# Attention probabilities turned by VectorE in 32 by 32 blocks and regrouped through memory, in place of TensorE transposes

## The chip, the cores and the metric

The kernel runs on one core of a Trainium2 chip. The metric is the time of one execution on the device, in microseconds (us), as the median of several executions. A profile is one execution taken by the hardware profiler; its span runs from the first to the last instruction. The engines are PE (TensorE: matmuls; PEld is its weight load, which overlaps), DVE (VectorE), ACT (ScalarE), POOL (GpSimd) and SP (SyncE, which here only issues DMAs). Each engine takes its instructions in program order and waits at a semaphore in place: whatever is queued behind the waiting instruction waits too.

## The reference, cut

```python
def block(x, ctx, g_xattn, g_ffn, ...):                 # x (4, 512, 1024), ctx (4, 64, 1024)
    x = x + tanh(g_xattn) * attention(layernorm(x), ctx, ctx, Wq, Wk, Wv, Wd)
    x = x + tanh(g_ffn) * quantised_ffn(layernorm(x), ...)
    return x

def attention(q, k, v, Wq, Wk, Wv, Wd):                 # 32 heads, 8 key heads, 128 per head
    queries, keys, values = rope(q @ Wq.T), rope(k @ Wk.T), v @ Wv.T
    scores = einsum('bhqd,bhkd->bhqk', queries, keys) * 128 ** -0.5      # 512 rows x 64 keys
    attn = softmax(where(causal, scores, finfo.min))
    return einsum('bhqk,bhkd->bhqd', attn, values) @ Wd.T
```

The probabilities of a head are (512 query rows) x (64 keys). They come out of the softmax with query rows on the partitions, and the product with the values needs keys on the partitions, so each tile has to be turned.

## The kernel before

Products are made in three f32r matmuls (a value is split into a rounded high part, made by ACT, and a remainder, made by DVE or POOL): high x high, low x high, high x low. After the keys and values (the first 100 us) come two halves of two batches each, and after them the feed-forward part (from about 1400 us).

A half has 32 **units** (`UNITS`): a pair of query heads of one batch. Four units (two pairs x two batches, `UPG`) make a **group**, one key head, 8 groups a half. While TensorE makes the queries of unit u it also does the score of unit u-1, and for the group before it the products `values` (the value head times Wd, 8 per group, `vw`) and `outputs` (probabilities times `vw`, 16 per group, added to `acc` by DVE's `add`). The order is written out by hand in each engine's `slot(half, u)`, by `kind` = u % 4; `filled` says that there is a group before, so it holds for 28 of the 32 units of a half, and for 7 kinds 0.

On TensorE a slot is eight parts of the queries (`queries(unit, 0..7)`, 6 matmuls of 512 columns each: parts 0 to 3 in one PSUM bank, 4 to 7 in another), one `score` (16 entries in the profile, 128 columns each), one `turn_probs`, and some `outputs` (6 matmuls each) and `values` (3 matmuls each). `turn_probs(unit - 2)` turns the 128x512 tile `prob` with four 128x128 transposes into a PSUM bank. ACT's `copy_probs` copies that bank to `pt_hi`, DVE's `lower_probs` makes `pt_lo`, and `outputs` reads both. `outputs(gg - 1, 0)` in kind 0 is the first to need the probabilities of the last kind 2; `outputs(gg - 1, 8)` in kind 2 needs those of kind 3.

DVE makes the softmax in two steps: `softmax_a` masks, takes the greatest and subtracts into `prob`; ACT's `exponential` follows; `softmax_b` sums and scales `prob` (signals `p_done`). The rotation of the queries is `turn_first` (signals `ropea_done`, frees the first query bank), `turn_second` (`ropeb_done`, frees the second) and an addition on POOL (`rope_done`), on which the score waits.

SP holds all loads of this part in one queue: `load_wq` (four DMAs of 256 KB in runs of 256 bytes, at each even slot, once `q_done` says that the unit before is finished), `load_wd` (256 KB, one for each `values`, into a ring of three, once the `values` that read the slot is done), `load_k`, `load_v`. In slot order: kind 0 has load_wq, a wd, load_k, a wd, load_v; kind 2 load_wq and two wd; kind 3 four wd, of which the last waits for `values(gg, 5)`, close to the slot's end.

## Time and profile before

| | us |
|---|---|
| median of 3 runs (1577.19 to 1580.86) | 1579.97 |
| the profiled execution | 1578.66 |
| its span | 1576.8 |
| PE busy | 1488.0 |
| DVE busy | 991.6 |
| ACT busy | 537.3 |
| POOL busy | 624.8 |

The profiled execution is 1.86 us longer than its span (what lies around it) and 1.3 us shorter than the median. Busy shares are averages over stages: the two halves of attention lie between about 110 and 1400 us. In all views L is the line of the kernel before, and a matmul's duration in the timeline includes its passage through the array, so that consecutive ones overlap; the distance between starts is the pace.

### The profile page before, as it was taken

What the parts mean: (1) busy time and instruction counts of PE and PEld (TensorE: products, weight loads), DVE (VectorE), ACT (ScalarE), POOL (GpSimd) and SP (SyncE); (2) the same over time, 40 slices, a digit from 0 to 9 for tenths busy, and PEclk for the clock granted to TensorE, in tenths of its full rate; (3) what the DMA queues carried; (4) which work ended last, traced back from release to release, by engine and by line L of the source; (5) the groups of instructions that cost most, each with busy time, mean ns of one, the idle gap of its engine ahead of it and who ended that gap; (6) DMA issues with size and microseconds to landing.
All of it is one profiled execution on the core that took longest, in us unless ns stands there. A gap on an engine that the chain in (4) does not pass through costs nothing.

```text
span 1576.8 us, 19235 instructions
## 1 busy us (share of the span) xinstructions
PE 1488.0 (94%) x7488; PEld 1221.0 (77%) x7488; DVE 991.6 (63%) x1536; ACT 537.3 (34%) x829; POOL 624.8 (40%) x403
## 2 busy tenths in 40 slices
PE   6789999999999999998898999999999999966996
PEld 6678888888888888877777888888888888854553
DVE  4846565656565656565565656565656565668995
ACT  4314141414132313144232313231313232317884
POOL 2525343333333333330434333333333334114996
PEclk9889999999999999999999999999999999998999
DMA  9524222222222222227142212122222221192553
GB/s 307 183 60 97 55 74 56 74 56 74 56 74 56 69 60 64 66 62 240 28 164 58 74 42 74 42 69 48 62 52 59 54 57 38 43 277 87 194 180 141
DMA packets 192842, 142.92 MB, mean 91 GB/s; under 512 B 147184, under 2 KB 161520, under 8 KB 192368
## 3 DMA queue, kind: packets, MB, share of 16 engines
q1 hardware_dynamic: 192320, 138.54, 30.8%
q0 software_dynamic: 432, 3.15, 1.0%
q8 instruction: 60, 0.98, 0.3%
q14 instruction: 30, 0.25, 0.1%
HBM read 124.88 MB, written 19.92 MB: 92 GB/s over the span
## 4 chain that ended last, share of the span: by engine, by line
PE 81%; DVE 7%; ACT 3%; POOL 3%; DMA 2%; SPq 2%; issue 1%; POOLq 0%; ACTq 0%; DVEq 0%
PE psum L498 17%; PE psum L500 16%; PE psum L499 16%; PE psum L552 7%; PE psum L587 7%; PE psum L589 7%; PE psum L588 7%; POOL go L1165 2%; PE psum L561 2%; SPq L321 1%; DVE stat L1237 1%; DVE sc L1531 1%; ACT xg L1035 1%; DMA wv_raw<-in_wv_t 1%; ACT xu L1036 1%
## 5 line engine op out<-in xcount | busy, mean ns | idle before, releaser
L498 PE MATMUL psum<-xt_hi,wq_hi 128*128 128x512 f32 x1024 | 407.9, 398 | 17.4 <-DVE rot L1289 9.7
L500 PE MATMUL psum<-xt_hi,wq_lo 128*128 128x512 f32 x1024 | 401.7, 392 | 0.0
L499 PE MATMUL psum<-xt_lo,wq_hi 128*128 128x512 f32 x1024 | 401.5, 392 | 0.0
L1097 POOL TENSOR_TENSOR rot<-rot 128x1024 f32<-128x1024 f32 x64 | 153.6, 2400 | 464.4 <-DVE rot L1297 462.5
L1345 DVE TENSOR_TENSOR acc<-psum,acc 128x512 f32<-128x512 f32 x256 | 176.0, 689 | 164.3 <-PE psum L589 162.2
L1069 POOL TENSOR_TENSOR wd_lo<-wd_raw,wd_hi 128x512 fp32r<-128x512 f32 x128 | 164.4, 1291 | 230.7 <-ACT wd_hi L842 230.7
L498 PEld LDWEIGHTS psum<-xt_hi,wq_hi 128*128 128x128 f32 x1024 | 194.1, 190 | 57.4 <-DVE xt_lo L1193 7.9
L1193 DVE TENSOR_TENSOR vw_lo<-psum,vw_hi 64x512 fp32r<-64x512 f32 x256 | 176.2, 689 | 82.3 <-ACT vw_hi L878 76.4
L500 PEld LDWEIGHTS psum<-xt_hi,wq_lo 128*128 128x128 f32 x1024 | 194.0, 189 | 41.5
L499 PEld LDWEIGHTS psum<-xt_lo,wq_hi 128*128 128x128 f32 x1024 | 194.4, 190 | 38.7
L878 ACT ACTIVATE vw_hi<-psum 64x512 fp32r<-64x512 f32 x256 | 151.6, 592 | 211.6 <-PE psum L500 208.4
L1069 POOL TENSOR_TENSOR wq_lo<-wq_raw,wq_hi 128x512 fp32r<-128x512 f32 x128 | 163.8, 1297 | 145.0 <-ACT wq_hi L837 144.9
L587 PE MATMUL psum<-vw_hi,pt_hi 128*128 128x512 f32 x512 | 206.7, 404 | 6.5 <-DVE pt_lo L1193 4.3
L589 PE MATMUL psum<-vw_hi,pt_lo 128*128 128x512 f32 x512 | 200.5, 392 | 0.0
L588 PE MATMUL psum<-vw_lo,pt_hi 128*128 128x512 f32 x512 | 200.4, 391 | 0.0
L867 ACT ACTIVATE pt_hi<-psum 128x512 fp32r<-128x512 f32 x64 | 38.3, 598 | 303.3 <-PE psum L561 303.3
L882 ACT ACTIVATE prob<-prob 128x512 f32<-128x512 f32 x64 | 40.3, 630 | 284.6 <-DVE prob L1312 284.6
L552 PEld LDWEIGHTS psum<-kblk,rot 128*128 128x128 f32 x1024 | 125.8, 194 | 10.3 <-issue 5.2
L1304 DVE TENSOR_TENSOR psum<-psum,cst 128x128 f32<-128x128 f32 x64 | 19.2, 300 | 179.8 <-PE psum L552 179.8
L552 PE MATMUL psum<-kblk,rot 128*128 128x128 f32 x1024 | 126.4, 277 | 4.4 <-POOL rot L1097 4.4
L587 PEld LDWEIGHTS psum<-vw_hi,pt_hi 128*128 128x128 f32 x512 | 96.8, 189 | 28.2 <-DVE pt_lo L1193 5.6
L589 PEld LDWEIGHTS psum<-vw_hi,pt_lo 128*128 128x128 f32 x512 | 96.5, 189 | 20.6
(128 smaller groups left out, 1965.6 us busy)
## 6 DMA issues: line engine op xcount, KB each, us to landing
wq_raw<-in_wq_t SPq DMA_DIRECT2D x128, 256.0 KB, 4.5
wd_raw<-in_wd_t SPq DMA_DIRECT2D x128, 256.0 KB, 3.0
acc<-in_x SPq DMA_DIRECT2D x16, 512.0 KB, 9.5
x_scratch<-acc SPq DMA_DIRECT2D x16, 512.0 KB, 6.9
xa<-x_scratch SPq DMA_DIRECT2D x16, 512.0 KB, 3.3
xb<-x_scratch SPq DMA_DIRECT2D x16, 512.0 KB, 4.3
xn<-in_x SPq DMA_DIRECT2D x10, 512.0 KB, 4.7
wk_raw<-in_wk_t SPq DMA_DIRECT2D x4, 1024.0 KB, 9.1
```

Of the source, the lines that this page charges most:

```text
L498: pe.matmul(dst, a_hi, b_hi, start=start, stop=False)
L499: pe.matmul(dst, a_hi, b_lo, start=False, stop=False)
L500: return pe.matmul(dst, a_lo, b_hi, start=False, stop=stop)
L552: ins = pe.matmul(scores[:, t * P:(t + 1) * P], rot[:, 0, j, t * P:(t + 1) * P], kblk[:, j, 2 * b:2 * b + 2, :].rearrange("p a k -> p (a k ...
L587: pe.matmul(dst, p_hi, vw_hi[:, p, b, cols], start=(p == 0), stop=False)
L588: pe.matmul(dst, p_hi, vw_lo[:, p, b, cols], start=False, stop=False)
L589: ins = pe.matmul(dst, p_lo, vw_hi[:, p, b, cols], start=False, stop=(p == 1))
L878: act.activation(vw_hi[rows, p, bl, cols], bank(V_BANK + i % 2)[rows, :], ACT.Copy).then_inc(vw_hi_done, 1)
L1069: pool.tensor_tensor(dst, full, hi.bitcast(F32), ALU.subtract).then_inc(done, 1)
L1097: pool.tensor_tensor(rot[:, 0, :, :], rot[:, 0, :, :], rot[:, 1, :, :], ALU.add).then_inc(rope_done, 1)
L1193: dve.tensor_tensor(dst, full, hi.bitcast(F32), ALU.subtract).then_inc(done, 1)
L1345: dve.tensor_tensor(acc[:, tile, cols], bank(O_BANK + c % 2), acc[:, tile, cols], ALU.add).then_inc(o_done, 1)
```

## The change

The four TensorE transposes of a unit are dropped for units 0 to 29 of each half (`moved`), 60 of 64. For these, DVE's `softmax_b` gets one more instruction, a transpose of `prob` in place in blocks of 32 by 32 (signals `turned_done`). SP gets `move_probs(unit - 1)` at the end of a slot's list: it waits for the transpose, stores `prob` (256 KB, 2 KB a partition) to a new scratch tensor in memory, waits until that has landed (`p_out`), waits until the tile `pt_raw` is free, and issues four loads of 64 KB each, one for each 32 keys, which gather runs of 32 floats (128 bytes) into 32 partitions of `pt_raw`. ACT and DVE then split `pt_raw` in place of the PSUM bank. `pt_raw` takes over the memory of `kv_b`, which is free by then.

The new tile has the four 32-blocks of keys on partitions 32c to 32c+31, with the rows in the order t, a, i, which is the order that `outputs` reads.

Around it the order changes: in kind 0 the score stands ahead of `outputs(gg - 1, 0)` on TensorE; ACT's `copy_probs` goes behind the copy of value 6 and a split of wd (kind 0) or behind the two splits of wq (kinds 1 and 2); DVE's `lower_probs` goes behind `lower_values(gg - 1, 6)` (kind 0) or behind `turn_first` (kinds 1 and 2), and DVE's `softmax_a` goes ahead of `add(gg - 1, 0)`. `softmax_a` of the next unit, which overwrites `prob`, waits for the store in place of the TensorE transposes. In kind 3 ACT and DVE keep their order.

SP, from the four wd of kind 3 into kind 0, before:

```order
L327 DMA wd_raw<-in_wd_t 128x512 [waits vw_ps] x6
L321 DMA wq_raw<-in_wq_t 128x8x64 [waits q_done]
L321 DMA wq_raw<-in_wq_t 128x8x64 x3
L327 DMA wd_raw<-in_wd_t 128x512 [waits vw_ps]
L379 DMA kblk<-k_scratch 64x2x64 [waits s_done]
```

The same place after the change:

```order
L344 DMA wd_raw<-in_wd_t 128x512 [waits vw_ps] x4
L423 DMA p_scratch<-prob 128x512 [waits turned_done]
L429 DMA pt_raw<-p_scratch 32x16x32 [waits pt_lo_done,p_out]
L429 DMA pt_raw<-p_scratch 32x16x32 x3
L338 DMA wq_raw<-in_wq_t 128x8x64 [waits q_done]
L338 DMA wq_raw<-in_wq_t 128x8x64 x3
L344 DMA wd_raw<-in_wd_t 128x512 [waits vw_ps]
L396 DMA kblk<-k_scratch 64x2x64 [waits s_done]
```

A store with its wait and four loads now stand between the last wd of kind 3 and the loads of wq.

ACT in kind 0 of a filled group, before:

```order
L867 ACTIVATE pt_hi<-psum 128x512 [waits o_ps,pt_ps]
L878 ACTIVATE vw_hi<-psum 64x512 [waits o_ps,vw_ps]
L878 ACTIVATE vw_hi<-psum 64x512
L842 ACTIVATE wd_hi<-wd_raw 128x512 [waits wd_in0]
L837 ACTIVATE wq_hi<-wq_raw 128x512 [waits wq_in1] x2
L842 ACTIVATE wd_hi<-wd_raw 128x512 [waits wd_in1]
L878 ACTIVATE vw_hi<-psum 64x512 [waits o_ps,vw_ps]
L878 ACTIVATE vw_hi<-psum 64x512
L882 ACTIVATE prob<-prob 128x512 [waits sub_done]
```

The same after the change:

```order
L910 ACTIVATE vw_hi<-psum 64x512 [waits o_ps,vw_ps]
L910 ACTIVATE vw_hi<-psum 64x512
L869 ACTIVATE wd_hi<-wd_raw 128x512 [waits wd_in0]
L899 ACTIVATE pt_hi<-pt_raw 128x512 [waits pt_in1,o_ps]
L864 ACTIVATE wq_hi<-wq_raw 128x512 [waits wq_in1] x2
L869 ACTIVATE wd_hi<-wd_raw 128x512 [waits wd_in1]
L910 ACTIVATE vw_hi<-psum 64x512 [waits o_ps,vw_ps]
L910 ACTIVATE vw_hi<-psum 64x512
L914 ACTIVATE prob<-prob 128x512 [waits sub_done]
```

The copy of the probabilities stands behind value 6 and one wd, and takes its data from DMAs; the copy of value 7 (the second pair of `vw_hi`) still stands behind the two pieces of wq.

DVE from the end of kind 3 (row scaling of `prob`) to the end of kind 0, after the change:

```order
L1357 TENSOR_TENSOR prob<-prob,red 128x512 [waits share_done]
L1362 STREAM_TRANSPOSE prob<-prob 128x512 [waits p_done]
L1225 TENSOR_TENSOR vw_lo<-psum,vw_hi 64x512 [waits vw_hi_done] x2
L1329 TENSOR_TENSOR rot<-psum,cst 128x1024 [waits rope_done,q_done]
L1225 TENSOR_TENSOR vw_lo<-psum,vw_hi 64x512 [waits vw_hi_done] x2
L1225 TENSOR_TENSOR pt_lo<-pt_raw,pt_hi 128x512 [waits pt_hi_done]
L1336 TENSOR_TENSOR psum<-psum,cst 128x128 [waits s_done]
L1340 TENSOR_REDUCE red<-psum 128x8 [waits mask_done]
L1346 TENSOR_TENSOR prob<-psum,red 128x512 [waits p_out,max_done]
L1384 TENSOR_TENSOR acc<-psum,acc 128x512 [waits o_ps]
L1225 TENSOR_TENSOR vw_lo<-psum,vw_hi 64x512 [waits vw_hi_done] x2
L1321 TENSOR_TENSOR rot<-psum,cst 128x1024 [waits s_done,qa_done]
```

The transpose stands directly behind the scaling, so all that followed it follows one instruction later. The core of the diff:

```diff
+    p_dram = nc.dram_tensor("p_scratch", (2, 4, 32, BT, 4, 32), F32, kind="Internal").ap()
...
+        def moved(unit):
+            return unit % UNITS < UNITS - 2
...
+            def move_probs(unit):
+                n = moves(unit)
+                sp.wait_ge(turned_done, n)
+                sp.dma_start(p_dram[n % 2, :, :, :, :, :].rearrange("a q t c i -> (a q) (t c i)"),
+                             prob[:, :, :].rearrange("p s k -> p (s k)")).then_inc(p_out, 16)
+                sp.wait_ge(p_out, 16 * n)
+                if unit:
+                    sp.wait_ge(pt_lo_done, unit)
+                for c in range(4):
+                    sp.dma_start(pt_raw[32 * c:32 * c + 32, :, :, :],
+                                 p_dram[n % 2, :, :, :, c, :].rearrange("a q t i -> q t a i")).then_inc(pt_in[n % 2], 16)
...
+                    if u >= 1 and moved(unit - 1):
+                        move_probs(unit - 1)
...
                 if kind == 0:
-                    if filled:
-                        turn_probs(unit - 2)
...
                     queries(unit, 2)
                     if filled:
-                        outputs(gg - 1, 0)
+                        score(unit - 1)
...
                     queries(unit, 3)
                     if filled:
-                        score(unit - 1)
+                        outputs(gg - 1, 0)
                         values(gg - 1, 7)
...
+                if moved(unit):
+                    blocks = prob[:, :, :].rearrange("p s (m k) -> p s m k", k=32)
+                    dve.wait_ge(p_done, unit + 1)
+                    dve.transpose(blocks, blocks).then_inc(turned_done, 1)
```

## Rows read from the trace of the kernel before

**Rows 1.** The page: span, busy us (share of the span) and instructions.
```profile
span 1576.8 us, 19235 instructions
PE 1488.0 (94%) x7488; PEld 1221.0 (77%) x7488; DVE 991.6 (63%) x1536; ACT 537.3 (34%) x829; POOL 624.8 (40%) x403
```

**Rows 2.** Busy time by stretch: each engine's us (instructions), clock, DMA share, GB/s.
```profile
400.00:600.00 200.00, 200.00 (x983) 168.51 (x982) 118.88 (x182) 51.66 (x90) 72.01 (x48) 1.00 0.25 61
```

**Rows 3.** Timeline of PE: start us, us, what. 23 matmuls left out of one run.
```profile
499.77 0.39 PE L500 MATMUL psum<-xt_hi,wq_lo 128*128 128x512 f32 x1
...
505.21 0.39 PE L500 MATMUL psum<-xt_hi,wq_lo 128*128 128x512 f32 x1
505.44 0.60 PE L561 MATMUL psum<-cst,prob 128*128 128x128 f32 x4
...
506.11 0.39 PE L588 MATMUL psum<-vw_lo,pt_hi 128*128 128x512 f32 x1
```

**Rows 4.** The chain of waits from 400 to 600 us: start us, us, what.
```profile
505.60 0.44 PE psum L561 x4
514.23 1.78 PE psum L552 x16
```

**Rows 5.** Timeline, all engines but PE: end of a kind 3, and kind 0.
```profile
544.19 0.33 SPq L327 DMA_DIRECT2D wd_raw<-in_wd_t  x1
...
544.32 0.69 DVE L1323 TENSOR_TENSOR prob<-prob,red 128x512 f32<-128x512 f32 x1
545.04 1.41 DVE L1193 TENSOR_TENSOR vw_lo<-psum,vw_hi 64x512 fp32r<-64x512 f32 x2
545.55 3.12 SPq L321 DMA_DIRECT2D wq_raw<-in_wq_t  x4
546.38 1.21 DVE L1297 TENSOR_TENSOR rot<-psum,cst 128x1024 f32<-128x1024 f32 x1
547.36 0.60 ACT L867 ACTIVATE pt_hi<-psum 128x512 fp32r<-128x512 f32 x1 [1.95 <-PE psum L561]
547.66 2.40 POOL L1097 TENSOR_TENSOR rot<-rot 128x1024 f32<-128x1024 f32 x1 [8.41 <-DVE rot L1297]
547.99 0.69 DVE L1193 TENSOR_TENSOR pt_lo<-psum,pt_hi 128x512 fp32r<-128x512 f32 x1 [0.41 <-ACT pt_hi L867]
...
552.70 1.15 ACT L837 ACTIVATE wq_hi<-wq_raw 128x512 fp32r<-128x512 f32 x2 [1.40 <-DMA wq_raw<-in_wq_t]
...
553.75 0.61 ACT L842 ACTIVATE wd_hi<-wd_raw 128x512 fp32r<-128x512 f32 x1
...
557.08 1.41 DVE L1193 TENSOR_TENSOR vw_lo<-psum,vw_hi 64x512 fp32r<-64x512 f32 x2
...
560.75 0.69 DVE L1323 TENSOR_TENSOR prob<-prob,red 128x512 f32<-128x512 f32 x1
```

**Rows 6.** The page, DMA issues: count, KB each, median us to landing.
```profile
wq_raw<-in_wq_t SPq DMA_DIRECT2D x128, 256.0 KB, 4.5
...
out_x<-res SPq DMA_DIRECT2D x8, 512.0 KB, 2.9
...
kblk<-k_scratch SPq DMA_DIRECT2D x64, 32.0 KB, 2.1
...
k_scratch<-kv_stage SPq DMA_DIRECT2D x2, 256.0 KB, 4.0
```

**Rows 7.** SP's line of the key loads: an issue's duration, ns min/median/max.
```profile
L379 SPq DMA_DIRECT2D kblk<-k_scratch x64: 468/607/1343, 81.4 to 1309.4; - x64
```

**Rows 8.** SP's line of the wq loads: issue, ns min/median/max; landing, us.
```profile
L321 SPq DMA_DIRECT2D wq_raw<-in_wq_t x128: 545/721/7254, 31.4 to 1300.0; - x128
...
DMA to landing us min/median/max: 3.4/4.5/12.3
```

**Rows 9.** DMA from 500 to 515 us, 40 slices of 0.375 us: one load of wq.
```profile
GB/s 0 0 0 0 0 0 44 0 0 0 0 0 0 0 0 68 185 285 279 264 249 219 223 218 191 215 231 150 18 0 0 0 0 0 0 0 0 0 0 0
DMA packets 4161, 1.07 MB, mean 71 GB/s; under 512 B 4160, under 2 KB 4160, under 8 KB 4160
```

More of the change, by code:

```diff
@@ L161, in gated_block @@
             acc = sb(s, "acc", [HTILES, DIM], F32)
-            kv_b = sb(s, "kv_b", [2 * KVC], F32)
+            with ExitStack() as over:
+                kv_b = sb(over, "kv_b", [2 * KVC], F32)
+            pt_raw = sb(s, "pt_raw", [BT, 4, 32], F32)
         with ExitStack() as s:
@@ L221, in gated_block @@
         pt_ps, pt_hi_done, pt_lo_done = sem("pt_ps"), sem("pt_hi_done"), sem("pt_lo_done")
+        turned_done, p_out = sem("turned_done"), sem("p_out")
+        pt_in = [sem("pt_in0"), sem("pt_in1")]
         vw_ps, vw_hi_done, vw_lo_done = sem("vw_ps"), sem("vw_hi_done"), sem("vw_lo_done")
@@ L279, in kv_bank, with moves, turns @@
             return bank(S_BANK + b % 2)
+        def moved(unit):
+            return unit % UNITS < UNITS - 2
+        def moves(unit):
+            return unit + 1 - 2 * (unit // UNITS)
+        def turns(unit):
+            return unit % UNITS - (UNITS - 2) + 1 + 2 * (unit // UNITS)
         def there(n):
@@ L557, in turn_probs @@
                 pe.wait_ge(p_done, unit + 1)
-                if unit:
+                if turns(unit) > 1:
                     pe.wait_ge(pt_lo_done, unit)
@@ L625, in slot @@
                     if filled:
-                        turn_probs(unit - 2)
                         outputs(gg - 1, 3)
@@ L644, in slot @@
                 if kind == 2:
-                    turn_probs(unit - 2)
                     if filled:
@@ L676, in slot @@
                         outputs(gg - 1, 15)
-                    turn_probs(unit - 2)
                     queries(unit, 3)
@@ L863, in copy_probs @@
                 p, b, gg = (unit // HB) % 2, unit % HB, unit // UPG
-                act.wait_ge(pt_ps, unit + 1)
                 if gg >= 1:
                     act.wait_ge(o_ps, (gg - 1) * OPG + (b + 1) * 2 * BT)
-                act.activation(pt_hi[:, p, b, :], p_turned, ACT.Copy).then_inc(pt_hi_done, 1)
+                if moved(unit):
+                    act.wait_ge(pt_in[moves(unit) % 2], 64 * ((moves(unit) + 1) // 2))
+                    src = pt_raw[:, :, :, :].rearrange("p t a i -> p (t a i)")
+                else:
+                    act.wait_ge(pt_ps, turns(unit))
+                    src = p_turned
+                act.activation(pt_hi[:, p, b, :], src, ACT.Copy).then_inc(pt_hi_done, 1)
             def copy_values(gg, i):
@@ L908, in slot @@
                 if kind == 1:
+                    next_wq(unit, 2)
+                    next_wq(unit, 3)
                     if filled:
                         copy_probs(unit - 2)
-                    next_wq(unit, 2)
-                    next_wq(unit, 3)
                     if unit > 1:
@@ L1309, in softmax_a @@
                 dve.wait_ge(max_done, unit + 1)
-                if unit:
-                    dve.wait_ge(pt_ps, unit)
+                if unit and moved(unit - 1):
+                    dve.wait_ge(p_out, 16 * moves(unit - 1))
+                elif unit:
+                    dve.wait_ge(pt_ps, turns(unit - 1))
                 dve.tensor_tensor(prob[:, :, :], view, red[:, 0, :].unsqueeze(2).broadcast_to([P, 2 * BT, KEYS]),
@@ L1328, in lower_probs @@
                 dve.wait_ge(pt_hi_done, unit + 1)
-                lower(pt_lo[:, p, b, :], p_turned, pt_hi[:, p, b, :], pt_lo_done)
+                src = pt_raw[:, :, :, :].rearrange("p t a i -> p (t a i)") if moved(unit) else p_turned
+                lower(pt_lo[:, p, b, :], src, pt_hi[:, p, b, :], pt_lo_done)
             def lower_values(gg, i):
@@ L1357, in slot @@
                         turn_second(unit - 1)
+                        lower_values(gg - 1, 6)
                         lower_probs(unit - 2)
-                        lower_values(gg - 1, 6)
+                        softmax_a(unit - 1)
                         add(gg - 1, 0)
-                        softmax_a(unit - 1)
                         lower_values(gg - 1, 7)
@@ L1375, in slot @@
                     if filled:
-                        lower_probs(unit - 2)
                         add(gg - 1, 3)
@@ L1381, in slot @@
                     if filled:
+                        lower_probs(unit - 2)
                         add(gg - 1, 5)
@@ L1391, in slot @@
                     turn_second(unit - 1)
-                    lower_probs(unit - 2)
                     if filled:
@@ L1398, in slot @@
                     turn_first(unit)
+                    lower_probs(unit - 2)
                     if filled:
```

5 lines of the change are left out of this document (3 added, 2 removed).

## The prediction

> **What bounds the kernel now.** I read the page first, then the busy time by stretch, then TensorE's timeline and the chain of waits inside one stretch, then the timeline of the other engines around one boundary of groups, and last the DMA rows. The page says that TensorE is busy for 94% of the span [rows 1], and the stretch from 400 to 600 us says more: 200.00 of 200 us at clock 1.00, which is the 2.4 GHz level, with VectorE at 118.9 and ScalarE at 51.7 [rows 2]. So in steady attention nothing but TensorE's own work sets the pace. An instruction taken from TensorE is worth its full time, until something that it hid comes late. The run of 512-column matmuls gives the pace: 24 steps from 499.77 to 505.21, 0.227 us each [rows 3]. So a part of the queries, and an `outputs`, takes 1.36 us, a `values` 0.68, and a score 1.78 [rows 4].
>
> **What is removed.** Four transposes stand between a start at 505.44 and the second matmul behind them at 506.11 [rows 3]; without them that would be one step, so they cost 0.67 - 0.23 = 0.44 us, and the chain puts the same 0.44 on them [rows 4]. 60 units x 0.44 = **26.4 us**, all of it on TensorE's path. Nothing hides it, so the largest gain is 1578.7 - 26.4 = 1552.3, made against the profiled execution (1578.66), which is 1.3 below the median.
>
> The Trainium skill ("VectorE: DVE Perf Modes", The three transpose paths) prices a 128x128 transpose at 390 ns on TensorE. By that figure the gain would be 60 x 4 x 0.39 = 94 us; the row shows 0.11 each in a pipeline, and the sum goes by the row.
>
> **What is added: where it could come late.** VectorE's transpose of 128x512 has no row. Every f32 operation of 128x512 there takes 0.69 us, and one of 128x1024 takes 1.21 [rows 5]; since each element is read and written once I take 0.69, keep 1.21 as the upper end and 0.52 (the difference of the two, which leaves out their fixed part) as the lower. VectorE has room for it over a group (about 80 us), so what counts is the chain through memory. In kinds 1 and 2 the probabilities of the unit before arrive with much to spare: the ones that land in kind 1 are first read in kind 2 (`outputs(8)`), and those of kinds 0 and 1 wait for kind 2's. The tight place is kind 2's probabilities, which are made at the end of kind 3 and read by `outputs(gg - 1, 0)` in the middle of kind 0, in 14 filled kinds 0.
>
> I count from the start of kind 0 (`q_done`, before: the wq issue at 545.55 [rows 5]). The scaling of `prob` ends at 544.32 + 0.69 = 545.01, that is -0.54, and with the transpose after it `turned_done` comes at -0.54 + 0.03 + 0.69 = +0.18. SP has issued its last wd by then (544.19 [rows 5]). The store of 256 KB: 2.1 (32 KB) and 4.0 (a store of just this shape, but amid the loads of the start) are the ends, and a store of 512 KB in a calmer stretch lands in 2.9 [rows 6]; I take 2.6, so `p_out` comes at +2.8. Four issues, 0.65 each (medians 0.61 and 0.72 for patterns with several strides [rows 7, 8]), end at +5.4. The last starts at +4.75 and lands 2.6 later (2.1 for 128 small runs [rows 6], 3.4 at least for 1,024 [rows 8], here 512): **+7.35**. ScalarE copies, VectorE follows 0.63 behind and takes 0.69 [rows 5]: `pt_lo` at **+8.7**.
>
> TensorE would reach `outputs(0)` after four parts of queries, one `values` and the score: 4 x 1.36 + 0.68 + 1.78 = **+7.9**. So it waits about 0.8. Inside this the score itself waits a little: `turn_second` starts behind the transpose, at 0.83 + 0.03 + 0.69 = +1.55, and POOL's sum ends 1.28 + 2.40 later [rows 5], +5.2, against an unhindered +4.8; that wait is covered by the one for `outputs(0)`, as the order puts the score ahead.
>
> The second thread is what stands behind `move_probs` on SP: the four loads of wq, which used to go out at 0 and were used at 552.70, 7.15 later [rows 5]. Now they go out at +5.4 and are there at +12.55. On ScalarE they hold the copy of value 7, which starts 1.05 + 0.61 = 1.67 after them (552.70, 553.75 [rows 5]); VectorE's `lower_values(7)` 0.63 later; from its start to the end of the row scaling it takes 557.08 to 561.44, 4.36 [rows 5]; then comes the transpose, 0.72, and `add(1)`, 0.69. Sum: 12.55 + 1.67 + 0.63 + 4.36 + 0.72 + 0.69 = **+20.6**. `outputs(3)`, the second piece of work in kind 1, waits for `add(1)`: unhindered it would start after 8 parts of queries, 3 `outputs`, 2 `values`, one score and one part more, 18.1 + 1.4 = +19.5. That is 1.1 to 1.2 late, and it contains the 0.8 from above. After it kind 1 has slack: its own probabilities (kind 3's) are turned about 1 us into the slot and land at +9 of it, ahead of `lower_probs` behind `turn_first` at about +13; the sum for its score needs +6, and the score stands at +8.2. In kinds 2 and 3 wq and wd come 2 to 3 us later than before, and are still there before they are used. So the loss is **14 x 1.2 = 16.8 us** and the forecast 1578.7 - 26.4 + 16.8 = **1569**.
>
> Both ends of that loss. With the lower values throughout (transpose 0.52, store 2.1, issues 0.47 [rows 7], last landing 2.1) the wq thread ends at about +19.2 and `pt_lo` at about +7.1: no wait, 1552. With the upper (store 4.0, issues 0.72, landing 3.4) wq's thread is 2.9 late and `pt_lo` 3.2: 14 x 3.2 = 45, 1597. The break-even wait is 26.4 / 14 = 1.9 us a group, only 0.7 above what I take.
>
> **Rival A: the cover holds.** All of the chain is hidden and 26.4 us come off: 1552, range to 1558. For it: every duration that I took lies above a measured lower end. Against it: it needs nearly all of them at that end at once.
>
> **Rival B: slower, the short runs.** The loads come in 2,048 runs of 128 bytes. A load of wq moves 4,096 runs of 256 bytes in about 4.5 us (twelve slices between 185 and 285 GB/s [rows 9]), 1.1 ns a run over all queues; at that pace 2,048 runs take 2.25 us, less than the four issues. If a run of 128 bytes costs twice one of 256, they take 4.5: the last lands 1.9 later, wq's runs queue behind them, the wait per group is 1.2 + 1.9 = 3.1, and the result is 1578.7 - 26.4 + 43 = 1596. It decides from the point where short runs need more than about 1.5 times the time of the longer (0.7 us beyond what I take). The Trainium skill ("DMA: Bandwidth & Descriptors", Specifications) speaks for this rival: transfers of under 512 bytes are done as a read, a change and a write. Against it stands that runs of 256 bytes already fall under that rule, and still run at 185 to 285 GB/s [rows 9].
>
> **Rival C: slower, the transpose is long.** If VectorE turns at half its pace, 1.21 us [rows 5], the delay enters twice, ahead of the store and ahead of `add(1)`: the wait is 1.2 + 1.04 = 2.25 a group, 31.5 us in all, and the result 1584. The Trainium skill (same page and section as above) gives 311 ns for 128x128 on VectorE, four of which would be 1.24 us. No run shown here has such an instruction.
>
> **Rival D: near no change.** The chain is 0.5 to 0.9 us longer than I take it, by a store of 3.3 for instance, and 14 waits of 1.7 to 2.1 eat the gain: 1575.5 to 1582.
>
> **How the numbers follow.** 0.2% is 3.2 us, about what a measurement of this kernel can tell from no change. My own forecast (1558 to 1575.5, likeliest 1569) gets 0.40; A 0.15; D 0.17; B 0.18; C and longer chains of other kinds 0.10. Faster is 0.40 + 0.15 = 0.55, same 0.17, slower 0.28. The likeliest case's own range is 1558 to 1575; the range that should hold 8 times in 10 takes in A and B: 1553 to 1598.
>
> **What the profile after would show.** TensorE's transposes of `prob` at 16 in place of 256; VectorE's transposes, 60 of them, at 0.69 (C: 1.2); the store landing in 2.6 and the loads in 2.6 (B: above 4). The idle time ahead of TensorE's first `outputs` of a filled kind 0 should be about 0.8 with `pt_lo` as its releaser, and a few tenths ahead of `outputs(3)` with `acc`, each 14 times, none in kinds 2 and 3. ScalarE's wait for wq should grow in kind 0 by about 5 us. I would be wrong if waits show in kinds 1 to 3 as well (the wq loads of kind 2 go out about 3 us into the slot), since these would come 14 or more times on top, or if the waits are absent, as then the chain is shorter than every row I read suggests.

## The result, and the profile after

| | median us | ratio to the kernel before, with its 95% interval |
|---|---|---|
| before | 1580.41 (4 runs) | 1 |
| after | 1596.86 (4 runs) | 1.0112 [1.0086, 1.0137] |

The change makes the kernel 16.5 us slower; the forecast was 1569.0, faster. The profiled executions stand 1576.8 us before [rows 1] and 1600.0 us after, 23.2 apart, and the accounts below are made between these two. Both are single executions (the one after took 1601.8 us, 5 above its median), so stretches between them are good to some tenths, and the time ahead of the first score to a few us.

The page of the changed kernel, its lines that answer to [rows 1] and [rows 6]:

```profile
span 1600.0 us, 19101 instructions
...
PE 1473.9 (92%) x7235; PEld 1199.3 (75%) x7248; DVE 1034.7 (65%) x1596; ACT 537.6 (34%) x829; POOL 631.5 (39%) x403
```

```profile
wq_raw<-in_wq_t SPq DMA_DIRECT2D x128, 256.0 KB, 4.6
```

TensorE has 253 instruction records less (240 are the transposes of 60 units; the other 13 are matmul records that this trace lacks) and is busy 14 us less, yet the end is 23 us later: it idles. By stretch (columns as in [rows 2], which had 200.00 us of TensorE in 400 to 600):

```profile
400.00:600.00 200.00, 196.18 (x934) 163.22 (x933) 125.44 (x192) 53.42 (x93) 73.90 (x49) 1.00 0.40 94
...
800.00:1000.00 200.00, 181.94 (x845) 150.85 (x844) 122.96 (x199) 58.61 (x100) 70.80 (x48) 0.95 0.38 98
1000.00:1200.00 200.00, 193.93 (x930) 161.47 (x929) 122.21 (x186) 55.15 (x96) 75.51 (x51) 1.00 0.36 82
```

3.8 us idle in 200 in half 0, 6.1 in half 1, and something worse between 800 and 1000. What TensorE waits for, after (line, releaser: us in total, times, longest):

```profile
PE psum L584 <- POOL rot L1129: 19.2, 16, 4.7
...
PE psum L530 <- DVE rot L1321: 14.5, 3, 10.1
PE psum L619 <- DVE acc L1384: 11.0, 13, 1.5
...
PE psum L619 <- DVE pt_lo L1225: 6.9, 7, 1.6
...
PE psum L530 <- DVE vw_lo L1225: 3.5, 1, 3.5
```

The same view of the kernel before:

```profile
PE psum L498 <- DVE rot L1289: 9.7, 3, 5.2
...
PE psum L552 <- POOL rot L1097: 4.4, 2, 2.6
PE psum L587 <- DVE pt_lo L1193: 4.3, 4, 1.6
PE psum L587 <- DVE acc L1345: 2.0, 3, 0.9
```

The waits for `acc`, for `pt_lo` and 11.5 of the 19.2 us for the score's `rot` are many small ones, of the kind that the prediction spoke of. The 10.1 and the 3.5 are single ones that it did not, and so are two of the waits for `rot`, 3.01 us at 791.61 and 4.66 at 812.11, in slots 2 and 3 of half 1 (1.82 and 2.59 in the kernel before).

**Where in time.** DVE masks each of the 64 scores once, and the start of these 64 operations, less their start in the kernel before, gives the lead or lag at each unit. Where it grows although 0.44 us a unit were taken off TensorE, the sum of both was lost.

| stretch between masks | lag grows by | saved there | lost | forecast of the loss |
|---|---|---|---|---|
| start to unit 1 | 1.4 | 0.4 | 1.9 | 0 |
| 1 to 4 (first group of half 0, first filled kind 0) | 6.7 | 1.3 | 8.0 | 1.2 |
| 4 to 28 (six filled groups of half 0) | -0.1 | 10.6 | 10.4 | 7.2 |
| 28 to 32 | 0.5 | 0.9 | 1.4 | 0 |
| 32 to 36 (first group of half 1, first filled kind 0) | 10.1 | 1.8 | 11.8 | 1.2 |
| 36 to 60 (six filled groups of half 1) | 5.3 | 10.6 | 15.9 | 7.2 |
| 60 to the end | -0.7 | 0.9 | 0.2 | 0 |
| sum | 23.2 | 26.4 | 49.6 | 16.8 |

Of the 11.8 us between units 32 and 36, 3.5 are lost up to unit 34, in the short slots 2 and 3, and 8.3 behind it, at the first filled kind 0. The 1.9 us ahead of unit 1 are there at the first score, where nothing has been moved yet. Within a group the lag falls by 0.47 us a unit where there is no wait (units 4, 5 and 6), a little more than the 0.44 counted.

**The filled groups.** The boundary that the prediction walked, at its counterpart after (kind 0 starts at about 553.55), on SP, ACT and DVE:

```profile
553.02 0.71 DVE L1362 STREAM_TRANSPOSE prob<-prob 128x512 f32<-128x512 f32 x1
```

```profile
553.76 0.33 SPq L423 DMA_DIRECT2D p_scratch<-prob  x1
556.02 2.60 SPq L429 DMA_DIRECT2D pt_raw<-p_scratch  x4
558.67 4.31 SPq L338 DMA_DIRECT2D wq_raw<-in_wq_t  x4
```

```profile
560.70 0.63 ACT L899 ACTIVATE pt_hi<-pt_raw 128x512 fp32r<-128x512 f32 x1 [1.92 <-DMA pt_raw<-p_scratch]
566.27 1.15 ACT L864 ACTIVATE wq_hi<-wq_raw 128x512 fp32r<-128x512 f32 x2 [4.94 <-DMA wq_raw<-in_wq_t]
```

```profile
558.91 2.02 PE L584 MATMUL psum<-kblk,rot 128*128 128x128 f32 x16 [0.67 <-POOL rot L1129]
...
574.34 0.50 PE L619 MATMUL psum<-vw_hi,pt_hi 128*128 128x512 f32 x1 [0.36 <-DVE acc L1384]
```

In kind 0's own clock: turned +0.2 (forecast +0.18), copy of `pt` +7.15 (landing forecast +7.35), wq's copy +12.7 (+12.55), `outputs(3)` behind `add(1)` +20.8 (+20.6). So the arrival times of the two threads were walked rightly here. The waits stand elsewhere, though: the score waits, 0.67 us here and 0.67 to 1.72 in each of the twelve groups between units 4 and 28 and between 36 and 60, where the prediction had 0.4 inside a wait of 0.8 for `pt_lo`; and `outputs(0)` waits for `pt_lo` in three of the twelve. And one group isn't the mean of fourteen: in half 1 the same wq loads take longer from issue to copy. There, at the kind 0 behind 1082:

```profile
1082.59 3.54 SPq L338 DMA_DIRECT2D wq_raw<-in_wq_t  x4
```

```profile
1091.27 1.16 ACT L864 ACTIVATE wq_hi<-wq_raw 128x512 fp32r<-128x512 f32 x2 [6.06 <-DMA wq_raw<-in_wq_t]
...
1099.34 0.50 PE L619 MATMUL psum<-vw_hi,pt_hi 128*128 128x512 f32 x1 [1.50 <-DVE acc L1384]
```

8.7 us from issue to copy in place of 7.6, and 1.50 us of wait in place of 0.36.

What goes with these late loads shows in the DMA view of the stretch from issue to copy. Here it is, from 1082.59 to 1091.27, and then the same group of the run with TensorE first (below), from 1056.41 to 1063.44, which takes 7.0:

```profile
DMA packets 5751, 1.54 MB, mean 177 GB/s; under 512 B 5612, under 2 KB 5624, under 8 KB 5750
...
q8 instruction: 1, 0.02, 0.9%
```

```profile
DMA packets 5447, 1.39 MB, mean 197 GB/s; under 512 B 5356, under 2 KB 5356, under 8 KB 5447
```

The one packet over 8 KB is 16 KB on the queue that the profile calls `instruction`. It starts 6.2 us behind the first wq issue and takes 1.3 us. The first three wq loads land 3.9, 4.9 and 6.4 us behind that issue, much as elsewhere, but the fourth lands at 8.7, not at 7.0. In half 1 of the changed kernel such packets come three to a group, and one of them falls 5.1 to 6.4 us behind the wq issue in all six groups. Over the 72 filled kinds 0 between units 4 and 28 and between 36 and 60 of the six kernels that move the probabilities in short runs and load wq from SP in runs of 256 bytes (the changed one and five of the runs below):

| 16 KB instruction packet while the four wq loads are under way | kinds 0 | last wq load lands after, us | mean |
|---|---|---|---|
| none | 33 | 7.0 to 7.4 | 7.2 |
| starts before 4.8 us | 11 | 7.3 to 8.2 | 7.6 |
| starts at 4.8 us or later | 28 | 7.1 to 8.8 (24 of them 7.8 or more) | 8.1 |

The group around such a kind 0 (from two units before it to two behind it) loses 1.3 us by the mean without such a packet, 1.5 with an early and 2.2 with a late one (66 of the 72; behind the others the half ends). No run moved such a packet by itself, so this is a coincidence read from traces and not an experiment.

**The single waits.** Slot 2 of half 0 holds no `outputs`, so it is short, and the store and loads of the first unit now stand on SP ahead of its wq loads; on ACT the copy of the probabilities and the exponential stand behind wq:

```profile
122.57 4.33 SPq L338 DMA_DIRECT2D wq_raw<-in_wq_t  x4
```

```profile
129.95 1.15 ACT L864 ACTIVATE wq_hi<-wq_raw 128x512 fp32r<-128x512 f32 x2 [15.22 <-DMA wq_raw<-in_wq_t]
131.01 0.62 ACT L899 ACTIVATE pt_hi<-pt_raw 128x512 fp32r<-128x512 f32 x1
131.53 0.62 ACT L914 ACTIVATE prob<-prob 128x512 f32<-128x512 f32 x1
```

```profile
136.59 0.77 PE L530 MATMUL psum<-wd_hi,v_t 128*128 128x512 f32 x1 [3.46 <-DVE vw_lo L1225]
...
138.01 0.63 PE L530 MATMUL psum<-xt_hi,wq_hi 128*128 128x512 f32 x1
138.43 0.63 PE L531 MATMUL psum<-xt_lo,wq_hi 128*128 128x512 f32 x1
```

```profile
137.00:141.60 4.60, 4.60 (x12) 3.54 (x12) 3.21 (x5) 2.33 (x4) 2.62 (x2) 0.50 0.41 71
```

Behind the wait the granted clock is 0.50, the 1.2 GHz level. Twelve matmuls, counted from the first behind the wait, go at 0.43 us a step in place of 0.227 [rows 3], which adds 2.5 us to the 3.46. The other place is the start of the first filled kind 0 of half 1. There SP has the probabilities' move, then eight reloads of x (512 KB each), then wq:

```profile
826.11 2.60 SPq L429 DMA_DIRECT2D pt_raw<-p_scratch  x4
828.80 4.61 SPq L463 DMA_DIRECT2D acc<-in_x  x8
833.47 10.89 SPq L338 DMA_DIRECT2D wq_raw<-in_wq_t  x4
```

```profile
847.80 1.15 ACT L864 ACTIVATE wq_hi<-wq_raw 128x512 fp32r<-128x512 f32 x2 [16.45 <-DMA wq_raw<-in_wq_t]
```

```profile
852.71 0.80 PE L530 MATMUL psum<-xt_hi,wq_hi 128*128 128x512 f32 x1 [10.09 <-DVE rot L1321]
```

The kernel before waits 5.23 us at this place, the changed one 10.09 and goes on at the lower level again (steps of 0.43 us from 853.30). From 830 to 840 us the DMA engines are busy all the time:

```profile
830.00:840.00 10.00, 10.00 (x50) 8.20 (x49) 3.03 (x5) 0.63 (x1) 0.35 (x1) 1.00 1.00 367
```

4 MB of x at 367 GB/s are 11.4 us, and wq is behind them: the last reload lands at 843.67, the first wq load at 843.87. VectorE's `turn_first`, the named releaser, only stands behind `lower_values(7)`, which needs ACT's copy of value 7, and that stands behind wq's copy.

### The profile page after: what moved, and what is told of

Its sections match the earlier page's. It is cut to its first block, busy times and chain, and to the rows that moved or that the text cites. A ratio compares the mean times of both kernels' runs of the same rounds, so it can differ in the third digit from the quotient of the medians.

```text
span 1600.0 us, 19101 instructions
## 1 busy us (share of the span) xinstructions
PE 1473.9 (92%) x7235; PEld 1199.3 (75%) x7248; DVE 1034.7 (65%) x1596; ACT 537.6 (34%) x829; POOL 631.5 (39%) x403
## 4 chain that ended last, share of the span: by engine, by line
PE 53%; DVE 16%; DMA 11%; SPq 7%; ACT 6%; issue 4%; POOL 3%; POOLq 0%; ACTq 0%; DVEq 0%
PE psum L530 10%; PE psum L531 9%; PE psum L532 9%; PE psum L619 6%; PE psum L621 6%; PE psum L620 6%; PE psum L584 5%; DMA wq_raw<-in_wq_t 4%; SPq L338 3%; DMA p_scratch<-prob 3%; SPq L429 3%; DVE vw_lo L1225 2%; POOL go L1197 2%; DVE prob L1357 1%; DVE red L1351 1%
## 5 line engine op out<-in xcount | busy, mean ns | idle before, releaser
L1101 POOL TENSOR_TENSOR wq_lo<-wq_raw,wq_hi 128x512 fp32r<-128x512 f32 x128 | 170.5, 1347 | 258.0 <-ACT wq_hi L864 257.6
L1384 DVE TENSOR_TENSOR acc<-psum,acc 128x512 f32<-128x512 f32 x256 | 172.2, 682 | 153.7 <-PE psum L621 153.1
L864 ACT ACTIVATE wq_hi<-wq_raw 128x512 fp32r<-128x512 f32 x128 | 74.9, 620 | 328.9 <-DMA wq_raw<-in_wq_t 328.9
L584 PE MATMUL psum<-kblk,rot 128*128 128x128 f32 x1024 | 129.1, 280 | 19.2 <-POOL rot L1129 19.2
L620 PEld LDWEIGHTS psum<-vw_lo,pt_hi 128*128 128x128 f32 x512 | 97.0, 189 | 18.1
```

Of the source, the lines that this page charges most:

```text
L584: ins = pe.matmul(scores[:, t * P:(t + 1) * P], rot[:, 0, j, t * P:(t + 1) * P], kblk[:, j, 2 * b:2 * b + 2, :].rearrange("p a k -> p (a k ...
L620: pe.matmul(dst, p_hi, vw_lo[:, p, b, cols], start=False, stop=False)
L1101: pool.tensor_tensor(dst, full, hi.bitcast(F32), ALU.subtract).then_inc(done, 1)
L1384: dve.tensor_tensor(acc[:, tile, cols], bank(O_BANK + c % 2), acc[:, tile, cols], ALU.add).then_inc(o_done, 1)
```

## The experiments

Times are medians; the kernel before was measured anew beside each set of runs, at 1578.49 to 1579.61 us, and each ratio is to its own. Two derived figures are used throughout: the **loss of a filled group**, (lag at unit 28 less lag at unit 4) / 6 + 4 x 0.44, and the same from 36 to 60 for half 1; and the **wq time**, from the issue of the first of the four loads to ACT's first copy, the mean over the same six kinds 0.

### Is it only the queue? wq on ScalarE's queue

```diff
-                        load_wq(unit // 2 + 1)          # in SP's slot
+                    load_wq(unit // 2 + 1)              # the same loads by act.dma_start, at the start of ACT's slot
```

> The changed kernel with one edit: the four loads of wq of an even unit are issued by ScalarE's queue at the start of its slot (after the same wait for q_done), no longer by SP behind the store and the loads of the probabilities. Theory 1 (what costs is the queue on SP: wq's loads stand behind the probabilities' round trip, and ScalarE's copies behind wq): the waits of TensorE for acc at outputs(3) go, so do the long single waits (3.5 us at 136 us, 10 us at 852 us) and the stretches at half clock behind them; what is left is about 1.1 us a group for the score's sum and pt_lo: about 1566 us, below both kernels. Theory 2 (the round trip of the probabilities itself is the bound): the waits only change their name, 1590 or more.

1618.81 us, 1.0253 [1.0220, 1.0287], 22 us above the changed kernel. The waits for `acc` are nearly gone, and TensorE now waits for `pt_lo`:

```profile
PE psum L613 <- DVE pt_lo L1232: 42.7, 17, 3.8
PE psum L578 <- POOL rot L1136: 19.6, 16, 4.2
```

A group loses 6.1 us in half 0 and 4.3 in half 1. The theory that only the place in SP's queue matters has fallen: wq's 1 MB then moves at the same time as the round trip and both slow down (a wq load lands in 5.4 us by median, not 4.6; a store in 2.3, not 2.0; and the slowest load of the probabilities in 6.1, not 4.4). From the store's issue to ACT's copy, kind 2's probabilities take 8.9 to 10.5 us, where the changed kernel has 6.6 to 8.4. It isn't ACT's own issuing that holds the copy up (four issues, 4.02 us in the group at 567): ACT then stands idle for 4.71 us until the loads have landed. The Trainium skill ("DMA: Bandwidth & Descriptors", Queues, rings and completion order) describes SyncE's and ScalarE's queues as rings on the same 16 DMA engines, which serve them in turn. This run agrees, with these times.

The control, the same edit in the kernel before:

> The kernel before with the same edit alone (wq's loads on ScalarE's queue, transposes on TensorE, nothing through memory). Theory 1: only the single wait of 5.2 us at 835 us (wq behind eight loads of x on SP) can go, so 1572 to 1575 us; more than that would mean that wq on ScalarE's queue is worth something by itself, and e1 has to be read against this run. Theory 2 expects the same.

1586.57 us, 1.0044 [1.0029, 1.0059], where 1572 to 1575 were expected: even without the move the other queue is no gain. Its one large wait is 11.42 us at 830.08, in the reload of x.

### Is it the traffic alone? The round trip in the kernel before, unread

```diff
+                    if u >= 1 and moved(unit - 1):
+                        move_probs(unit - 1)     # SP: waits for p_done, store, four loads into pt_raw, which nobody reads
+                if unit and moved(unit - 1):
+                    dve.wait_ge(p_out, 16 * moves(unit - 1))
```

> The kernel before, TensorE transposes and all orders kept, plus the store and the four loads of the probabilities for the 60 units, issued at the same place of SP's queue, into a tile that nobody reads. Theory 1: wq late on SP costs by itself, at least the single waits (3.5 us at the first group and the half clock behind it, 5 us more at 850 us): 1590 to 1600 us. Theory 2: nobody waits for the round trip, so 1578 to 1583 us.

1590.31 us, 1.0062 [1.0045, 1.0079]. Between units 4 and 28 the lag grows by 0.5 us, between 36 and 60 by 1.3: next to nothing a group. The single places do show: 2.1 us between units 1 and 4, 8.6 between 32 and 36, where TensorE waits 10.79 us at 845.32. So at the reload of x the loss comes from SP's queue and its traffic, whoever turns the probabilities. In the first group of half 0 these alone give 2.1 of the 8.0 us (a wait of 1.19 at 134.12, not of 3.46), and in slots 2 and 3 of half 1 next to nothing (1.81 and 2.97). The rest there, like the groups' loss, appears only where the probabilities are read as well, and with the order of ACT and DVE that goes with it; no run parts these two.

### How much is due to runs of 128 bytes?

```diff
-                    sp.dma_start(pt_raw[32 * c:32 * c + 32, :, :, :],
-                                 p_dram[n % 2, :, :, :, c, :].rearrange("a q t i -> q t a i"))...
+                    sp.dma_start(pt_raw[32 * c:32 * c + 32, :, :, :].rearrange("q t a i -> q (t a i)"),
+                                 p_dram[n % 2, c, :, :, :, :].rearrange("q t e i -> q (t e i)"))...
```

> The changed kernel, but each of the four loads fetches 32 whole rows of 2 KB in place of 512 runs of 128 bytes (the same bytes, the keys wrongly arranged, so this leaves out the regrouping). Rival B of the prediction (short runs are slow): landing falls from 2.6 to about 2.1 us and 5 to 15 us come off, 1582 to 1592 us. Theory 1: the issues on SP set the pace; with the simpler pattern an issue falls from 0.65 to about 0.35 us, wq goes out 1.2 us earlier and about as much comes off each of 14 groups, if at all because of issue time and not landing.

1579.23 us, 0.9998 [0.9988, 1.0007]: 17.6 less than the changed kernel, where 5 to 15 were expected. The loads, after and here (issue ns min/median/max; landing us):

```profile
L429 SPq DMA_DIRECT2D pt_raw<-p_scratch x240: 557/637/1518, 119.8 to 1386.2; - x120
...
DMA to landing us min/median/max: 2.3/2.6/4.4
```

```profile
L429 SPq DMA_DIRECT2D pt_raw<-p_scratch x240: 302/421/1172, 119.7 to 1362.4; - x120
...
DMA to landing us min/median/max: 1.8/1.9/2.7
```

From the first load's issue to ACT's copy it is 3.3 us in place of 4.75, the mean of the twelve kinds 0. A group loses 0.8 to 0.9. So regrouping in short runs costs 1.5 us of a 7 us thread, and that is as much as the whole result. Where no instruction packet of 16 KB falls among them, the last wq load lands 7.0 and 7.3 us behind the first issue here and 7.1 to 7.4 in the changed kernel, so it isn't the shortness of the runs ahead that makes the wq loads long. The first group still loses (2.56 us of wait at 135.59), and so does the reload of x (7.88 at 840.07).

### Earlier turn

```diff
-                    lower_values(gg, 4)
                     softmax_b(unit - 1)
+                    lower_values(gg, 4)
```

> The changed kernel, with one pair of VectorE's operations in the last slot of each group exchanged: the softmax row and the turn of the probabilities before, the remainder of value pass 4 behind. The probabilities of the unit whose outputs open the next slot are turned about 1.4 us earlier, so their store and their four loads start 1.4 us earlier. Theory 1 (the round trip through memory, 6.7 to 8.5 us from the store's issue to ScalarE's copy, is what makes TensorE wait for pt_lo and for the scores' slot of ScalarE): the waits for pt_lo at the start of a filled group go, 0.5 to 1.2 us in each of 14 groups are saved, about 1580 to 1590 us. Theory 2 (the four weight loads behind the move are what is late, since their end is set by the ring of the DMA engines and not by when the probabilities are turned): 1594 to 1600 us.

1593.49 us, 1.0091 [1.0076, 1.0107], against 1.0112 after: an effect of 3 us that the two intervals can't tell apart. Half 0 loses 1.6 a group, half 1 1.8. Neither theory's number is met. The score's wait falls from 0.67 to 0.27 us in all groups of half 0 and some of half 1, but `acc` is still waited for, 0.9 to 1.2 us in two groups of half 0 and four of half 1. The smaller loss in half 1 goes with a shorter wq time there (7.8 against 8.5 us), as the table below has it.

### The reload of x out of the way

```diff
-                    if u == 3 and half == 1:
-                        for t in range(HTILES): ...     # eight reloads ahead of kind 0's wq
+                    if half == 1 and u == 2:  reload_x(range(BT))            # behind load_wq
+                    if half == 1 and u == 4:  reload_x(range(BT, HTILES))    # behind load_v and load_k
```

> The changed kernel, with the eight reloads of x of half 1 taken out of slot 3 of that half: four of them behind the weight loads of slot 2, four behind the value and key loads of slot 4. If the queue of SyncE there (move of the probabilities, eight reloads, then four weight loads) makes the 10.09 us wait at 852.71 us and the half clock behind it, that wait shrinks to 1 or 2 us and the kernel takes 1586 to 1590 us. If what is late there is VectorE's own work, nothing changes: 1595 to 1599 us.

1580.96 us, 1.0008 [0.9999, 1.0018]: 16 us less than the changed kernel, where 7 to 11 were expected. In kind 0 wq now goes out at 822.43 and is copied at 830.49, and the 10.09 us wait is gone:

```profile
822.43 3.71 SPq L338 DMA_DIRECT2D wq_raw<-in_wq_t  x4
```

```profile
830.49 1.16 ACT L869 ACTIVATE wq_hi<-wq_raw 128x512 fp32r<-128x512 f32 x2 [5.46 <-DMA wq_raw<-in_wq_t]
```

Between units 32 and 36 the lag falls by 2.3 instead of growing by 10.1. That is 12.4 of the 20.2 us between the two profiled executions; 2.7 lie ahead of the first score (no work of this edit), 2.4 in the filled groups of half 1, and 2.7 in half 0 and the tail. The control in the kernel before:

> The kernel before, with the eight reloads of x of half 1 moved as in the run of the changed kernel: the control for that. Its wait of 5.23 us at 835.42 and the half clock behind it go to what the changed kernel with this edit shows (2.2 us): 1572 to 1576 us. If the reload cost only the changed kernel: 1579 to 1581.

1573.01 us, 0.9967 [0.9956, 0.9979]: 5.5 us off there too (7.0 in the lag between units 32 and 36, where the changed kernel gains 12.4). The reload was a flaw of both kernels, and the change made it nearly twice as dear.

### TensorE for the first four units of each half

```diff
-            return unit % UNITS < UNITS - 2
+            return 4 <= unit % UNITS < UNITS - 2
```

> The changed kernel, with the first four units of each half (those whose slots hold no outputs of an earlier group) turned by TensorE again, so 52 units instead of 60 go through memory. It gives back 8 x 0.44 = 3.5 us of transposes. If the single waits of the first group of each half (3.46 us at 136.59 with lower clock behind it, 3.01 at 791.61, 4.66 at 812.11) come from the move, which holds the weight loads back where slots are short, they fall to what the kernel before shows, 10 to 12 us in all: 1587 to 1590 us. If they come from anything else: 1600 us.

1572.65 us, 0.9956 [0.9941, 0.9971]: faster than before, and 24 us below the changed kernel where 7 to 10 were expected. The trace divides it: 6.2 us in the first group of half 0, 9.4 around 850, 3.5 and 8.0 in the filled groups of the two halves, 3.4 ahead of the first score, with 1.1 elsewhere (31.6 in all between these two executions, which stand further apart than the medians). The first two were the theory. The filled groups were not touched by the edit, and yet:

```profile
PE psum L584 <- POOL rot L1137: 12.9, 14, 3.0
...
PE psum L619 <- DVE pt_lo L1233: 4.8, 5, 1.6
PE psum L619 <- DVE acc L1392: 2.5, 5, 0.9
```

The waits for `acc` fall from 11.0 us to 2.5. The same four wq loads, behind the same move, take 7.25 to 7.3 us here by the mean, and no instruction packet of 16 KB starts later than 1.3 us behind their issue. So these packets fall elsewhere in this program than in the changed kernel. The edit in half 1 alone asked whether the first group's delay makes the later loads slow:

> The changed kernel with TensorE turning the first four units of half 1 alone, 56 units through memory. If each half's losses are its own: the 10.09 us wait with its half clock goes (about 9 us), the waits of 3.01 and 4.66 shrink by 2 or 3, the first group of half 0 keeps its 6: 1584 to 1588 us. In the filled groups of half 1 the query weights take 7.3 us if the first group's delay is what makes them slow, 8.4 us if it is something else.

1581.30 us, 1.0015 [1.0006, 1.0024], a little below the 1584 to 1588 expected. Around 850 it loses nothing; the first group of half 0 keeps its 7.5 us of lag. The wq times of its half 1 run from 7.2 to 8.6, neither of the two answers; the four above 7.6 have an instruction packet 4.9 to 6.0 us behind the issue (a fifth packet, at 6.3, goes with 7.2).

### All three

> The changed kernel with the three edits of the runs beside it together: remainder of pass 4 behind the turn, the reloads of x moved, the first four units of each half by TensorE. If their effects add: saved on TensorE 52 x 0.44 = 22.9 us, single waits as in the kernel before or less (-5 for the reload), a filled group's waits 0.5 to 1.5 us x 14 = 7 to 21 us: about 1565 us, 1555 to 1578. If the filled groups keep 1.8 to 2.7 us of wait each, 1580 us or more.

1564.99 us, 0.9902 [0.9885, 0.9918], at the 1565 expected, which was summed up from the kernel before. Against the changed kernel the three gains (3.4, 15.9 and 24.2 us) don't add, 43.5 against 31.9, mainly since the second and the third both mend the place at 850.

### Query weights in rows of 2 KB

```diff
-                for h in range(2):
-                    for j in range(2):
-                        sp.dma_start(dst[:, :, j, h, :], src[:, :, h, j, :])...      # runs of 256 bytes
+                for k in range(4):
+                    cols = slice(k * CH, (k + 1) * CH)
+                    sp.dma_start(wq_raw[:, pair % 2, cols], wq_t[pair % PAIRS, :, cols])...
-    ... .reshape(EC, P, PAIRS, 256).transpose(2, 1, 0, 3) ...                         # layout in memory
+    ... .reshape(EC, P, PAIRS, 2, 2, 64).transpose(2, 1, 0, 4, 3, 5) ...
```

> The changed kernel, with the query weights laid out in memory in the order in which they are used, so that each of the four loads of a pair moves rows of 2 KB in place of runs of 256 bytes; output the same. Theory (a filled group loses its time because these loads take 7.1 to 8.8 us from issue to ScalarE's copy in kind 0, with ScalarE's later work and the adds behind them): they take 4 us or less, the waits for acc (11.0 us in 13) go, and so do the 3.46 us wait at 136.59 with the lower clock behind it and most of the 10.09 at 852.71; 1570 us, 1562 to 1578. If only the groups gain and the single waits stay: 1583. If the round trip of the probabilities alone sets the time: no change, 1594 to 1600.

1578.49 us, 0.9996 [0.9986, 1.0007]: 18 us less than the changed kernel, above the 1570 expected. The waits for `acc` go to 2.4 us in 4, as the theory had it. The wq time is 6.2 to 7.2, not under 4: an issue takes 0.43 us and not 0.77, but a load lands in 4.1 (4.6 after):

```profile
L336 SPq DMA_DIRECT2D wq_raw<-in_wq_t x128: 327/432/1750, 34.8 to 1305.4; - x128
...
DMA to landing us min/median/max: 3.1/4.1/11.9
```

In the control below the same rows take 6.1 and 6.0, so with the move ahead of them they take 0.5 to 0.8 longer, and even without it they are far from 4. The single waits stayed (2.89 at 128.91; 7.8 in half 1), so that part of the expectation was wrong: the form of the loads is not their cause. The control:

> The kernel before, with the same layout of the query weights: the control of the run beside it. It waited for wq in ScalarE (102.8 us in 31), but only the first group and the reload of x show such waits on TensorE: 3 to 8 us less, 1572 to 1577 us. If it gains 20 us or more, the gain of the run beside it has nothing to do with the change.

1572.01 us, 0.9958 [0.9944, 0.9973]. The time is within the 1572 to 1577 expected, but not the place: the gain lies ahead of the first score (a lead of 6.5 us there, and the same 6.5 at unit 60), not in the first group and the reload. The kernel before hides wq in the groups in any form. The changed kernel gains the same 7 there, 12 more in the filled groups and 2.5 at the reload.

### The best version, and the change's own share

> The three edits of the run of 1564.99 us, and the query weights in rows of 2 KB. Waits for acc and what is left of the scores' waits go, up to 0.8 us a filled group: 1553 to 1560 us. If the waits left there are not of these loads: 1563 to 1567.

**1557.18 us, 0.9862 [0.9843, 0.9880]**, the fastest of those that do the whole work. The kernel before with the same two helps:

> The kernel before with both edits that help it alone: query weights in rows of 2 KB, reloads of x moved. If they add as ratios, 1578.5 x 0.9958 x 0.9967 = 1566.7 us, 1564 to 1569. The best version with the change (1557.18 us) is then 9 to 10 us faster by the change itself, against 52 x 0.44 = 22.9 us taken off TensorE.

1566.56 us, 0.9920 [0.9905, 0.9935]. So the change itself, for 52 units, is worth 9.4 us against a kernel mended in the same way (0.9862 / 0.9920 = 0.994), of the 22.9 that it takes off TensorE. (The exchange on VectorE, the third edit of the best version, was not tried in the kernel before, which shows no wait in a filled group that it could shorten.) Last, what the short runs still cost there, with the regrouping left out as above:

> The best version (1557.18 us) with the probabilities' loads as whole rows of 2 KB; the regrouping of the blocks is left out, so the output differs. Before, this took 1.4 us off the round trip and 17.6 us off the kernel. If the waits left for pt_lo (6.5 us in 9), acc (3.1) and the scores' slot (8.1 in 14) are the round trip's: 1548 to 1553 us. If they are not: 1555 to 1558.

1549.44 us, 0.9806 [0.9790, 0.9823]: 7.7 us, and a group loses 0.4.

### The wq time and the loss of a group, over the runs

| kernel | wq time, half 0 / half 1 | loss of a filled group, half 0 / half 1 |
|---|---|---|
| after | 7.5 / 8.5 | 1.7 / 2.65 |
| x reload moved | 7.4 / 8.3 | 1.45 / 2.25 |
| turn earlier | 7.7 / 7.8 | 1.6 / 1.8 |
| TensorE first, half 1 alone | 7.4 / 7.9 | 1.4 / 1.8 |
| TensorE first, both | 7.25 / 7.3 | 1.15 / 1.3 |
| all three | 7.25 / 7.5 | 1.25 / 1.45 |
| wq in rows | 6.6 / 6.8 | 1.2 / 1.2 |
| best version | 6.8 / 6.7 | 1.0 / 1.0 |
| long runs | 7.5 / 7.7 | 0.8 / 0.9 |
| best version with long runs | 6.8 / 6.4 | 0.4 / 0.4 |
| wq on ScalarE's queue | 11.1 / 10.6 | 6.1 / 4.3 |

With short runs, the loss stays at 1.0 to 1.2 below about 7.2 us; above, up to 8.5, it grows by about as much as the wq time. The two kernels with long runs lie below this line; in the first, the wq loads go out 4.1 us into kind 0, not 5.2. In the last row the round trip is late as well.

## Why the prediction failed, point by point

- **TensorE bound, 0.44 us a unit.** Right. Where there is no wait the lag falls by 0.47 us a unit.
- **The terms of the chain.** Nearly all right: VectorE's transpose 711 ns (0.69 taken, so no rival C; the 1.24 us made from the Trainium skill's 311 ns for 128x128 in bf16, "VectorE: DVE Perf Modes", The three transpose paths, is not borne out), the store's landing 2.0 (2.6), a load's issue 0.64 (0.65) and landing 2.6 (2.6).
- **"So the loss is 14 x 1.2".** Near in size for a wq time of 7.15, which came from one row of the kernel before: the runs with 7.3 us or less lose 1.0 to 1.3. But the changed kernel has 7.5 and 8.5, so the twelve groups between units 4 and 28 and between 36 and 60 lost 26.3 us, not 14.4. The time of an old load was kept as if it could not change. Where no instruction packet falls among the loads it does hold, 7.2; in all six groups of half 1 one does, and the mean is 8.5. The waits are also not where they were forecast: 0.67 us and more ahead of the score in all twelve groups, for `pt_lo` in three, and in half 1 0.9 to 1.5 for `acc` in each. The waits of these groups add up to 7.7 and 13.4 us in the two halves, 21.1 of the 26.3; the rest shows in no wait.
- **The step that failed most: "In kinds 1 and 2 the probabilities of the unit before arrive with much to spare", "In kinds 2 and 3 wq and wd come 2 to 3 us later than before, and are still there before they are used", and a sum over filled kinds 0 alone.** That holds in a filled group, where no wait shows in kinds 2 and 3. It was never walked for the first group of a half, where slots are short, nor for the kind 0 ahead of which SP has eight reloads of x. The two stretches of units 1 to 4 and 32 to 36 cost 19.8 us where the sum had 2.4: 17.4 of the 32.8 that the loss was too small by; 11.9 are the filled groups, 3.5 the rest (1.9 of it ahead of any moved unit). The trace of before had 5.23 us of wait at 835.42 to point at the second.
- **Rival B, short runs.** Its sign came true and its landing above 4 us did not. That its 1596 stands beside the measured 1596.86 is luck: it is made of 14 equal waits of 3.1, and what was measured is 1.7 and 2.65 a group and two long stretches. The runs of 128 bytes do cost 1.5 us of the thread and 17.6 us of the kernel, but that was within the terms taken, and the forecast that held those terms was still 28 us too low. So B is not why the forecast failed.
- **What would be wrong.** The prediction named waits in kinds 1 to 3, 14 or more times, as the sign of its failure; the signs were single waits, in slots 2 and 3 of a half and at the first filled kind 0 of half 1.

What stays open: whether the instruction packets are what delays the fourth wq load, since no run moved one by itself; what of the first group's loss is due to the order on ACT and DVE; and what makes the time of the first score differ by up to 3.7 us between kernels that are alike up to there (2.2 us behind the kernel before with the turn earlier, 1.6 ahead of it with TensorE first).

## What to carry to other kernels

Walk a moved load through every kind of slot in which the queue stands, the first and the short ones and the one with a bulk load above all, and not only through the steady one: two stretches of seven units in all make up 17.4 us of what the forecast missed here, the twelve filled groups 11.9. When work is taken from the bound engine and given a trip through memory, take the duration of the loads behind it as unknown too, and try the trade only where there is cover, with the old way kept where there is none (52 units instead of 60 turned 1.1% slower into 0.4% faster). And give a control to each mend: of the 2.5% between the changed kernel and the best version, 0.8% was to be had without the change.

## What the runs showed of the hardware that was not expected

- A wait on TensorE can cost more than itself: behind the 3.46 us one the granted clock was 0.50 for twelve matmuls, 2.5 us more. Its length alone doesn't tell: in the changed kernel the granted clock over the 5 us behind a wait of 3.01 us (at 791.61) was 1.00, and behind one of 2.20 us (at 768.62) 0.66. Behind 1.50 us (at 1099.34) it was 1.00.
- Putting a transfer on another engine's queue to get it past a round trip cost 22 us (1596.86 to 1618.81): both slow down.
- A load of 64 KB in 512 runs of 128 bytes lands in 2.6 us with 0.64 of issue, in 32 rows of 2 KB in 1.9 with 0.42; for wq, 256 KB, runs of 256 bytes against 2 KB rows changed the landing only from 4.6 to 4.1.
- 4 MB of x reloads hold the DMA engines at share 1.00 and 367 GB/s, and the wq load issued behind them lands 0.2 us behind the last of them, 10.4 us after its issue.
- Packets of 16 KB on the queue `instruction` move among the data's. Where one starts 4.8 us or more into four wq loads, the last of these lands at 8.1 us by the mean of 28, and at 7.2 by the mean of 33 where there is none.
